# Two VectorE products of an LSTM cell as one instruction over both parts, and a new order of the cell

## What was changed

The tiles g and c become the two halves of one tile gc, as i and f already are of ifo. For each half k of the columns one VectorE instruction multiplies [i, f] by [g, c], 2 x 64 columns on 128 partitions, in place over i and f. It waits for the sigmoid and the tanh of that half. The sum of its two parts goes to c. The tile ig is gone, and so are two instructions of each step. The order was: f*c (0), i*g (0), f*c (1), sum (0), i*g (1), transpose c (0), sum (1), transpose o (0), transpose c (1), transpose o (1). It becomes: products (0), products (1), sum (0), sum (1), transpose c (0), transpose c (1), transpose o (0), transpose o (1).

```diff
-        g = sb("g", [P, HS])
+        gc = sb("gc", [P, 2 * HS])
+        g, c = gc[:, 0:HS], gc[:, HS:2 * HS]
         ifo = sb("ifo", [P, 3 * HS])
-        ig = sb("ig", [P, HS])
-        c = sb("c", [P, HS])
...
-                def forget(k):
+                i_and_f, g_and_c = (v.rearrange("p (a c) -> p a c", a=2) for v in (ifo[:, 0:2 * HS], gc[:, :]))
+
+                def products(k):
+
                     dve.wait_ge(if_ready, 2 * t + k + 1)
+                    dve.wait_ge(g_ready, 2 * t + k + 1)
                     s = halves[k]
-                    nc.vector.tensor_tensor(c[:, s], ifo[:, HS + s.start:HS + s.stop], c[:, s],
-                                            ALU.mult).then_inc(fc_ready, 1)
-
-                def let_in(k):
-                    dve.wait_ge(g_ready, 2 * t + k + 1)
-                    nc.vector.tensor_tensor(ig[:, halves[k]], ifo[:, halves[k]], g[:, halves[k]],
-                                            ALU.mult).then_inc(ig_ready, 1)
+                    nc.vector.tensor_tensor(i_and_f[:, :, s], i_and_f[:, :, s], g_and_c[:, :, s],
+                                            ALU.mult).then_inc(ig_fc_ready, 1)
 
                 def add(k):
-                    dve.wait_ge(fc_ready, 2 * t + k + 1)
-                    dve.wait_ge(ig_ready, 2 * t + k + 1)
-                    nc.vector.tensor_tensor(c[:, halves[k]], c[:, halves[k]], ig[:, halves[k]],
+                    dve.wait_ge(ig_fc_ready, 2 * t + k + 1)
+                    nc.vector.tensor_tensor(c[:, halves[k]], i_and_f[:, 0, halves[k]], i_and_f[:, 1, halves[k]],
                                             ALU.add).then_inc(c_ready, 1)
...
-                forget(0)
-                let_in(0)
-                forget(1)
+                products(0)
+                products(1)
                 add(0)
-                let_in(1)
+                add(1)
                 turn(0)
-                add(1)
+                turn(1)
                 if plain:
                     dve.wait_ge(o_ready, t + 1)
                 else:
                     dve.wait_ge(os_ready, t - N32 + 2)
-                src = ifo[:, 2 * HS:3 * HS]
-                nc.vector.transpose(oT[:, halves[0]], src[:, halves[0]]).then_inc(oT_ready, 1)
-                turn(1)
-                nc.vector.transpose(oT[:, halves[1]], src[:, halves[1]]).then_inc(oT_ready, 1)
+                for s in halves:
+                    nc.vector.transpose(oT[:, s], ifo[:, 2 * HS + s.start:2 * HS + s.stop]).then_inc(oT_ready, 1)
```

More of the change, by code:

```diff
@@ L139, in lstm_residual_kernel @@
         hT_half = sem("hT_half")
-        fc_ready = sem("fc_ready")
-        ig_ready = sem("ig_ready")
+        ig_fc_ready = sem("ig_fc_ready")
         c_ready = sem("c_ready")
```

## What the kernel has to compute

```
xz = einsum('ntd,dk->ntk', x, Wx) + b
def step((h, c), xz_t):
    z = xz_t + h @ Wh                    # 32 x 2048
    ai, af, ao, ag = split(z, 4, axis=1)
    i, f, o, g = sigmoid(ai), sigmoid(af), sigmoid(ao), tanh(ag)
    c = f * c + i * g
    h = o * tanh(c)
    return (h, c), h
out = x + hs                             # hs: h of all 128 steps
```

## The kernel as it stood

| | |
|---|---|
| Time, median of 3 runs | 671.37 us (671.16 to 671.71) |
| Profiled execution | 673.82 us, span 672.0 us |
| TensorE matmul busy | 654.9 us (97%) |
| TensorE weight load busy | 425.7 us (63%) |
| VectorE busy | 521.3 us (78%), 2449 instructions |
| ScalarE busy | 416.0 us (62%) |
| Chain that ended last | PE 87%, DVE 8%, DMA 2%, ACT 2% |

### One profiled run, no edit

One profiled execution on the slowest core, in us unless ns is written; L12 is line 12 of the kernel. 1 busy time (PEld: TensorE's weight loads), 2 busy tenths in 40 slices (PEclk: granted clock), 3 DMA queues, 4 the chain that ended last, 5 costly groups with the idle time before them and its releaser, 6 DMA issues.

```text
span 672.0 us, 38500 instructions
## 1 busy us (share of the span) xinstructions
PE 654.9 (97%) x15736; PEld 425.7 (63%) x15736; DVE 521.3 (78%) x2449; ACT 416.0 (62%) x1464; POOL 1.9 (0%) x8
## 2 busy tenths in 40 slices
PE   7989999999999999999999999999999999999994
PEld 2323444444667777776777777777777767777762
DVE  3977787788787878778787878878787877878764
ACT  2575895775666666566666656666665656666552
POOL 0000000000000000000000000000000000000000
PEclk9999999999999999999999999999999999999999
DMA  8970000000000000000000000000000000000000
GB/s 326 414 290 10 18 10 19 18 12 18 20 12 20 16 16 8 16 16 11 12 16 16 8 16 16 15 8 16 16 8 16 16 16 8 16 16 8 18 19 17
DMA packets 13154, 26.20 MB, mean 39 GB/s; under 512 B 1456, under 2 KB 9904, under 8 KB 12080
## 3 DMA queue, kind: packets, MB, share of 16 engines
q1 hardware_dynamic: 13104, 25.50, 10.1%
HBM read 17.10 MB, written 8.39 MB: 38 GB/s over the span
## 4 chain that ended last, share of the span: by engine, by line
PE 87%; DVE 8%; DMA 2%; ACT 2%; issue 1%; SPq 0%; POOL 0%; ACTq 0%; DVEq 0%
PE z L224 53%; PE z L266 33%; DMA wx<-in_wx 2%; DVE wx_lo L589 1%; DVE c L633 1%; DVE wx_hi L769 1%; DVE wh_lo L589 1%; ACT wh_hi L498 1%; DVE ig L627 1%; DVE c L622 1%; ACT ifo L391 0%; DVE wx_magn L762 0%; DVE cT L638 0%; DVE oT L652 0%; ACT z L405 0%
## 5 line engine op out<-in xcount | busy, mean ns | idle before, releaser
L391 ACT ACTIVATE ifo<-z 128x128 f32<-128x128 f32 x256 | 71.8, 281 | 189.3 <-PE z L224 186.9
L266 PE MATMUL z<-wh,wx 128*32 128x256 f16 x4800 | 148.8, 273 | 0.0
L622 DVE TENSOR_TENSOR c<-ifo,c 128x64 f32<-128x64 f32 x256 | 57.6, 225 | 103.8 <-ACT ifo L391 103.4
L266 PEld LDWEIGHTS z<-wh,wx 128*32 128x32 f16 x4800 | 131.1, 97 | 10.7
L224 PE MATMUL z<-wh_hi,hT_hi 128*32 128x512 f16 x1936 | 126.2, 380 | 5.5 <-DVE hT_hi L675 5.5
L224 PE MATMUL z<-wh_lo,hT_hi 128*32 128x512 f16 x1936 | 125.9, 379 | 0.0
L224 PE MATMUL z<-wh_hi,hT_lo 128*32 128x512 f16 x1936 | 125.9, 379 | 0.0
L266 PE MATMUL z<-wx_hi,wx 128*32 128x256 f16 x2400 | 112.1, 273 | 0.0
L402 ACT ACTIVATE tanhcT<-cT 128x64 f32<-128x64 f32 x256 | 65.8, 257 | 39.8 <-DVE cT L638 34.7
L224 PEld LDWEIGHTS z<-wh_hi,hT_lo 128*32 128x32 f16 x1936 | 53.7, 97 | 50.7
L224 PEld LDWEIGHTS z<-wh_lo,hT_hi 128*32 128x32 f16 x1936 | 53.7, 97 | 50.7
(11 more groups left out here) (79 smaller groups left out, 790.4 us busy)
## 6 DMA issues: line engine op xcount, KB each, us to landing
out_y<-y SPq DMA_DIRECT2D x64, 128.0 KB, 1.7
x_all<-in_xT SPq DMA_DIRECT2D x15, 512.0 KB, 15.9
wx<-in_wx SPq DMA_DIRECT2D x4, 1024.0 KB, 11.6
wh<-in_wh SPq DMA_DIRECT2D x4, 1024.0 KB, 18.8
x_all<-in_xT SPq DMA_DIRECT2D x1, 320.0 KB, 3.1
bias_raw<-in_bias SPq DMA_DIRECT2D x1, 256.0 KB, 2.8
x_all<-in_xT SPq DMA_DIRECT2D x1, 192.0 KB, 21.6
hT<-in_h0T SPq DMA_DIRECT2D x1, 64.0 KB, 15.1
```

What stands on the lines that cost most here:

```text
L266: mm = pe.matmul(z[u][j * B:(j + 1) * B, part * H2:(part + 1) * H2], a[:, first + i * B:first + (i + 1) * B], b(i, j), start=False, stop=True,
L391: nc.scalar.activation(ifo_if[:, :, s], z_if[:, :, s], ACT.Sigmoid, scale=unscale).then_inc(if_ready, 1)
L622: nc.vector.tensor_tensor(c[:, s], ifo[:, HS + s.start:HS + s.stop], c[:, s], ALU.mult).then_inc(fc_ready, 1)
```

## A guess before measuring

The prediction took TensorE to bound the steady stage, so no gain there; about 0.4 us in the last four steps and a similar amount in the early ones gave 671.4 - 0.8 = 670.6 us, range 669.3 to 671.9.

## On the chip

The edit cost 1.5% of the run time.

The changed kernel takes 681.36 us (680.73 to 682.05, 4 runs) against 671.49 us (671.16 to 671.71, 4 runs): the ratio is 1.0147, 95% interval 1.0132 to 1.0162, so it is slower by 9.9 us. The forecast was 670.6 us, a gain of under 0.2%.

A forecast was written before the change was run, and what follows sets the result against it.

The forecast's parts named there:

- TensorE as the bound of the steady stage: Steady stage: TensorE's matmuls fill each step, 2.60 us wide and 2.29 us narrow, with no idle time before the next round.
- the slack of 0.03 us: Steady stage: h's lead over the matmuls is 0.27 us, against 0.24 us in the last step where TensorE waited.
- The step that failed: VectorE, second combined products: the second half's tanh ends at 403.64, so they start near 403.66.
- holds the next instruction back for 0.20 us: VectorE, behind the second products: they take about 0.28 us and let the next instruction begin 0.20 us later, at 403.86.
- six equal distances: VectorE, behind the products: five instructions at a pitch of 0.13 to 0.14 us, so first h begins near 404.69.
- The rival: VectorE: sum waits longer or the two-part product is slower; h 0.07 us late, 675 us; slower by over 0.2%: chance 0.10.
- The gain that was forecast: Whole kernel: 0.8 us less, 0.4 us in the last four steps and a similar amount in the early steps.
- 3 x 0.08 + 0.15 us: Last four steps, where TensorE waits up to 2.26 us for h: an earlier h saves 0.4 us.

The follow-up runs named there:

- run 29: Not a numbered run: the kernel before, unchanged, was run 29 times on the chip of the experiments and took 672.89 us.

## Review

### Why the prediction was wrong

**The cause.** The change is slower by 9.9 us mainly because each combined product begins 0.07 us later than its data would let it: it has two waits, and the one written last, for tanh, went to a separate semaphore instruction ahead of it. That makes the first h, for which TensorE begins its next round, come too late in every step. In the changed kernel the second tanh ends 680 ns after the start of the first sigmoid, that separate instruction passes at 716, and the product starts at 782: 102 ns after the tanh. A product that takes its late wait itself starts 32 to 33 ns after it. The new order of the transposes adds a smaller part (below). With nothing but the two wait lines exchanged, so that the separate instruction takes the sigmoid's wait, which is fulfilled long before, the product starts at 712 ns and the kernel takes 1.0002 times the time of before (0.9986 to 1.0019) instead of 1.0147. That is 0.0145 of the time, 9.7 of the 9.9 us, with all that followed from the delay. What the order adds then fits into the slack almost whole, so the two parts do not simply add up.

The Trainium skill, page "Perfetto Trace Analysis", section "DVE / Act Engine Instruction (TENSOR_ADD, Activation, etc)", has a VectorE instruction pushed into a wait queue, after which the sequencer goes on to decode the next. Its section "Sequencer-only Instruction (DRAIN, etc)" has an instruction of that kind wait on the sequencer itself. By that picture the product behind a separate wait is decoded and pushed only once the wait is over. The trace agrees: 65 and 66 ns lie between the start of the separate instruction and that of the product in the two halves.

**TensorE as the bound of the steady stage: right, and the slack of 0.03 us too, in five of six steps.** Before, the first h ended at 1978 ns. Its weight load started at 2033 and the first matmul of h only at 2067, with TensorE still at the work in front of it. In the changed kernel and in three of the kernels run beside it h did release the matmuls, and they started 55 or 56 ns after its end (2081 to 2136, 2047 to 2103, 2022 to 2078, 2013 to 2068), so h could have ended at about 2011: a slack of 33 ns. This is why so small a delay told. The first h now ends 103 ns later than before; less 33 that is 70, and the matmuls start 69 ns later. Another 10 ns go right behind it: the first four matmuls take 389 ns instead of 379, and the next four start 226 ns after them, not 216. That is so in each of the four kernels in which h releases TensorE, and in neither of the other two; why was not tried. In every sixth step, the last of a pass of the loop, there was no slack even before: the matmuls start 131 ns after the end of h in both kernels, and the step grows by the whole 103 ns (4929 to 5032), the others by 79 (4882 to 4961). The mean is 83 ns: 4891 becomes 4973.

**The step that failed: the second products start near 0.02 us after their tanh.** A product with a single wait does start close behind what it waits for (32 to 33 ns), but this instruction has two, and the prediction had no term for the second. The true figure is 0.10 us. That the product then holds the next instruction back for 0.20 us was right: 209 ns. Counted from the first sigmoid, the prediction had h start at 1720 ns and it starts at 1855: of these 135 ns 92 come from this start, 9 from the hold, 34 from what follows.

**From the start of the first sum to that of the first h: 0.83 us predicted, 0.86 found.** The prediction took six equal distances from one start to the next. Four of them were as assumed (126 to 136 ns); the one between the two transposes of c takes 161 ns, and the last, 180 ns, was a wait. The product of h has two waits too, and its separate one is for the transpose of o (0), the first half of the columns. With both transposes of c ahead of it, that transpose ends at 1751 ns, the separate instruction passes at 1789, and h starts at 1855; in the old order it passed at 1658, before the last transpose began, and h followed that transpose at 126 ns. With the old order of the transposes in the changed kernel, h starts at 1821, a step loses 34 ns less, and the ratio is 1.0077 in place of 1.0147.

**The length of h.** An h that follows the transpose at once takes 182 ns, one that starts after a wait takes 225. Its end, not its start, frees TensorE, and the prediction counted starts alone. With four separate products in the new order h started 1 ns later than before and ended 44 ns later, and the kernel took 1.0025 times the time of before.

**The rival had the right effect, the wrong reasons and half the size.** The prediction gave 675 us if h came 0.07 us late, less the slack: 0.04 us in each of 95 steps. Its reasons were a slow combined product or a sum that waits long for it; neither holds (292 ns, and 209 ns to the sum). The start was 59 ns late and the end 103, and the loss 83 ns a step. Over the 95 steps from 28 to 123 the trace has 7.7 us of it, and over steps 14 to 28 another 1.2. The last stretch adds 1.9 us, most of it from the clock: its fall to 1.2 GHz at 672.1 us catches the last 28 matmuls, and that step takes 6.50 us instead of about 5.0. In the kernel before and in the four other kernels run here the fall came at 667.1 to 672.5 us of the span, always 2.8 to 3.6 us behind the end of the last matmul. So in this one it did not come early; the matmuls came late. What sets the time of the fall was not tried. Against this, the changed kernel reached step 14 earlier by 2.8 us, mostly because the profiled execution of before (673.8 us) is slow up to there: it reaches step 14 at 113.0 us, all five other kernels at 109.8 to 110.2, and it lies above all four timed runs of before (671.71 us at most). How often the clock falls ahead of the last matmul is open; it was traced in one execution. The mean clock of the four executions of the changed kernel (0.996 to 0.998) does not tell, since the kernel before, run 29 times beside the experiments, shows 0.994 to 0.999. There the 15 runs with 0.997 or less have a median of 673.6 us, the other 14 one of 672.0, so some 1.5 us of the measured 9.9 may be how this fall happened to lie.

**The gain that was forecast is not shown.** With the waits exchanged and the old order of the transposes, the combined product gives 0.9979 of the time before (0.9967 to 0.9992), a step of 4890 ns, and an h that starts 45 ns earlier than before. But this h takes 226 ns and ends only 1 ns earlier, and the last steps, in which the prediction wanted 3 x 0.08 + 0.15 us, are no shorter: 24.42 us from step 123 to the end, 24.44 before. That the total came out near the forecast there is luck as far as these steps go; where its 1.4 us lie is open. The removed instructions were worth nothing in the steady stage, as said, since TensorE bounds it.

### What to carry to other kernels

When an instruction waits for two semaphores, ask which wait is fulfilled last and give that one to the instruction itself; here this was the one written first, and the separate instruction took the one written last. Look for such pairs where two instructions with one wait each are merged into one. A chain that is off the critical path by only 33 ns has to be budgeted by the ends of its instructions, with every wait as a term of its own. The product of h has such a pair as well; exchanging its two waits in place of the order of the transposes was not tried.

### What the runs showed of the hardware

- A wait in a semaphore instruction of its own costs 102 ns from the end of ScalarE's tanh to the start of VectorE's product, a wait in the product itself 32 to 33 ns. If it is fulfilled early it costs nothing that shows.
- The same 64-column product took 182 ns when it started 126 ns after the transpose in front of it had started, and 225 or 226 ns when it started 141 ns or more after it.
- Once h releases TensorE in each step, TensorE loses 10 ns a step beyond the wait: the first four matmuls take 389 ns, not 379, and the next four start 226 ns after them, not 216.
- TensorE's granted clock fell from 1.00 to 0.5 at 672.1 us, when three steps with idle time of 0.75, 1.53 and 2.26 us before their first matmuls lay behind it; the 28 matmuls that it caught cost about 1.5 us more. In the kernel before, idle times of 0.45, 1.43 and 2.26 us came ahead of a fall at 670.7 us, 3.5 us behind the end of its last matmul.
